# First-layer cross attention in steps of two key blocks, with four column groups for the denominators

## The edit

- The loop goes over 6 steps of two key blocks instead of 12 blocks. A step computes four score chunks, then all values and denominators of the step before, in one go. A fourth buffer holds the exponentials.
- Row scores are issued singly: one behind each score chunk, the rest of the step's seven behind the values. Maxima rows use two banks instead of three.
- The denominators use four column groups of 32 columns and 224 query rows each, instead of two of 64 and 448. Their result is copied as 128x224 and inverted, and two products with a selection matrix spread the reciprocals over the rows (in step 5 of the next sequence). The reciprocal moves behind the last maximum.
- The context goes to its place unnormalized and is multiplied there, from PSUM.
- The rotated keys stay in the load buffer, and GpSimd copies them to a single buffer of values. The rotation is spread over four steps.
- ScalarE copies the keys' transposes between the exponentials of step 0.

```diff
@@ -30,9 +30,11 @@
 H = 16
 LK, DC, DCQ = 1500, 64, 192
 KP, KC = 125, 12
+STEPS = KC // 2
 HALFQ = DCQ // 2
 MROW = 96
 NQ = H * S
+QUART = NQ // 4
...
-    b_pt = sb("b_pt", [KP, 3, NQ])
-    b_sum = sb("b_sum", [KP, NQ])
-    b_ones = sb("b_ones", [KP, DC])
+    b_pt = sb("b_pt", [KP, 4, NQ])
     b_kv = sb("b_kv", [KP, 2, KC, DC])
+    b_kvr = sb("b_kvr", [KP, KC, DC])
     b_rope = sb("b_rope", [KP, 2, KC, DC])
     b_tmp = sb("b_tmp", [KP, KC, DC])
-    b_kvr = sb("b_kvr", [KP, 2, KC, DC])
+    b_sum = sb("b_sum", [KP, NQ])
     cursor[0] = feat_base
     b_khi = sb("b_khi", [128, 2, KC * KP], F32R)
...
-    b_rs = sb("b_rs", [128, CHUNK])
+    b_sel = sb("b_sel", [128, 2, 128])
+    b_ones = sb("b_ones", [KP, 32])
     cursor[0] = xn_base
-    b_cs = sb("b_cs", [128, CHUNK])
+    b_ds = sb("b_ds", [128, QUART])
+    b_rec = sb("b_rec", [128, QUART])
...
@@ -647,40 +652,41 @@
         query_rest(H // 2 - 1, 7)
 
 
-        def maxima(b, j, done=None):
+        def keys_rest(b, j):
             for r in range(3):
                 dve.wait_ge(b_ktev.sem, b_ktev.at(3 * b + r + 1))
                 part = slice(4 * KP * r, 4 * KP * r + 4 * KP)
                 v.tensor_tensor(b_klo[0:DC, j, part], ps[0:DC, r, 0:4 * KP], b_khi[0:DC, j, part].bitcast(F32),
                                 ALU.subtract).then_inc(b_klev.sem, 1)
-            for c in range(8):
-                if c == 2 and done is not None:
-                    outputs(done)
-                for u in range(3):
-
-                    dve.wait_ge(b_rmm.sem, b_rmm.at(30 * b + 3 + 3 * c + u + 1))
-                    v.tensor_reduce(b_mx3[:, j, c, u:u + 1], ps[0:TILE, u, 0:4 * KP], AX.X, ALU.max
-                                    ).then_inc(b_mxd.sem, 1)
+
+        def maxima(b, j):
+            for k in range(24):
+                dve.wait_ge(b_rmm.sem, b_rmm.at(29 * b + 3 + k + 1))
+                v.tensor_reduce(b_mx3[:, j, k // 3, k % 3:k % 3 + 1], ps[0:TILE, k % 3, 0:4 * KP], AX.X, ALU.max
+                                ).then_inc(b_mxd.sem, 1)
             dve.wait_ge(b_mxd.sem, b_mxd.at(24 * (b + 1)))
             v.tensor_reduce(b_mx[:, j, :], b_mx3[:, j, :, :], AX.X, ALU.max).then_inc(b_mxc.sem, 1)
 
         def outputs(b):
 
-            dve.wait_ge(b_oev.sem, b_oev.at(b + 1))
             dve.wait_ge(b_dev.sem, b_dev.at(b + 1))
-            v.reciprocal(b_rs[:], b_rs[:]).then_inc(ch.sem, ch.one())
-            dve.wait_ge(ch.sem, ch.all())
-            v.tensor_tensor(q_ctx[:, :, bass.ds(S * b, S)], b_cs[:].rearrange("p (i s) -> p i s", s=S),
-                            b_rs[:].rearrange("p (i s) -> p i s", s=S), ALU.mult).then_inc(b_nrm.sem, 1)
-
+            v.reciprocal(b_rec[:], b_ds[:]).then_inc(b_rcp.sem, 1)
+            dve.wait_ge(b_spr.sem, b_spr.at(b + 1))
+            mine = q_ctx[:, :, bass.ds(S * b, S)]
+            v.tensor_tensor(mine, mine, ps[:, 0, 0:CHUNK].rearrange("p (i s) -> p i s", s=S), ALU.mult
+                            ).then_inc(b_nrm.sem, 1)
+
+        keys_rest(0, 0)
         maxima(0, 0)
         dve.wait_ge(xn_rdy.sem, xn_rdy.at(2 * NT))
+        keys_rest(1, 1)
         maxima(1, 1)
...
@@ -960,54 +966,53 @@
         queries_out(H // 2 - 1, True)
 
 
-        def keys_out(nb, nj):
-            if not (isinstance(nb, int) and nb == 0):
+        def keys_out(nb, nj, r):
+            if r == 0 and not (isinstance(nb, int) and nb <= 1):
                 act.wait_ge(b_st.sem, b_st.at(2 * KC * (nb - 1)))
-            for r in range(3):
-                act.wait_ge(b_rmm.sem, b_rmm.at(30 * nb + r + 1))
-                for e in range(2):
-                    ins = copy(b_khi[64 * e:64 * e + 64, nj, 4 * KP * r:4 * KP * r + 4 * KP],
-                               ps[0:DC, r, 0:4 * KP])
-                ins.then_inc(b_ktev.sem, 1)
+            act.wait_ge(b_rmm.sem, b_rmm.at(29 * nb + r + 1))
+            for e in range(2):
+                ins = copy(b_khi[64 * e:64 * e + 64, nj, 4 * KP * r:4 * KP * r + 4 * KP], ps[0:DC, r, 0:4 * KP])
+            ins.then_inc(b_ktev.sem, 1)
 
         def rows_out(nb, nj):
-            for r, n in enumerate((3, 3, 2)):
-                act.wait_ge(b_rmm.sem, b_rmm.at(30 * nb + 27 + r + 1))
-                nc.scalar.activation(b_q[MROW:MROW + 1, nj, 3 * TILE * r:3 * TILE * r + n * TILE], ps[0:1, r, 0:n * TILE],
+            for r in range(2):
+                act.wait_ge(b_rmm.sem, b_rmm.at(29 * nb + 27 + r + 1))
+                nc.scalar.activation(b_q[MROW:MROW + 1, nj, CHUNK * r:CHUNK * r + CHUNK], ps[0:1, 1 + r, 0:CHUNK],
                                      ACT.Copy, scale=-1.0).then_inc(b_row.sem, 1)
 
         def exps(b, c):
-            if c >= 3 or not (isinstance(b, int) and b == 0):
-                act.wait_ge(b_pv.sem, b_pv.at(KC * b + c - 2))
-                act.wait_ge(b_two.sem, b_two.at(KC // 2 * b + (c - 1) // 2))
+            n = STEPS * b + c // 2
+            if c % 2 == 0 and not (isinstance(n, int) and n < 2):
+                act.wait_ge(b_pv.sem, b_pv.at(n - 1))
+                act.wait_ge(b_two.sem, b_two.at(n - 1))
             for g in range(2):
                 act.wait_ge(b_st.sem, b_st.at(2 * KC * b + 2 * c + g + 1))
-                nc.scalar.activation(b_pt[:, c % 3, CHUNK * g:CHUNK * g + CHUNK], ps[0:KP, 3 + (2 * c + g) % 3, 0:CHUNK],
+                nc.scalar.activation(b_pt[:, c % 4, CHUNK * g:CHUNK * g + CHUNK], ps[0:KP, 3 + (2 * c + g) % 3, 0:CHUNK],
                                      ACT.Exp).then_inc(b_exp.sem, 1)
 
         def context_out(b):
 
-            act.wait_ge(b_pv.sem, b_pv.at(KC * (b + 1)))
+            act.wait_ge(b_pv.sem, b_pv.at(STEPS * (b + 1)))
+            copy(q_ctx[:, :, bass.ds(S * b, S)], ps[:, 6, 0:CHUNK].rearrange("p (i s) -> p i s", s=S)
+                 ).then_inc(b_oev.sem, 1)
+            act.wait_ge(b_den.sem, b_den.at(STEPS * (b + 1)))
             if not (isinstance(b, int) and b == 0):
-                act.wait_ge(b_nrm.sem, b_nrm.at(b))
-            copy(b_cs[:], ps[:, 6, 0:CHUNK]).then_inc(b_oev.sem, 1)
-
-        def denominators_out(b):
-
-            act.wait_ge(b_den.sem, b_den.at(KC // 2 * (b + 1)))
-            copy(b_rs[:], ps[:, 7, 0:CHUNK]).then_inc(b_dev.sem, 1)
+                act.wait_ge(b_rcp.sem, b_rcp.at(b))
+            copy(b_ds[:], ps[:, 7, 0:QUART]).then_inc(b_dev.sem, 1)
 
         def sequence(b, nb, nj):
-            for c in range(KC):
-                exps(b, c)
-                if c == 0 and not (isinstance(b, int) and b == 0):
+            for u in range(STEPS):
+                exps(b, 2 * u)
+                if u == 0 and nb is not None:
+                    keys_out(nb, nj, 0)
+                if u == 1 and not (isinstance(b, int) and b == 0):
                     context_out(b - 1)
-                if c == 1 and not (isinstance(b, int) and b == 0):
-                    denominators_out(b - 1)
-                if nb is not None and c == 10:
+                if u == 5 and nb is not None:
                     rows_out(nb, nj)
-                if nb is not None and c == 1:
-                    keys_out(nb, nj)
+                exps(b, 2 * u + 1)
+                if u == 0 and nb is not None:
+                    keys_out(nb, nj, 1)
+                    keys_out(nb, nj, 2)
 
 
...
-                p.tensor_tensor(kv, kv, b_rope[:, 0, :, :], ALU.mult).then_inc(ch.sem, ch.one())
-
-        def prepare(nb, nj):
-            kv = b_kv[:, nj, :, :]
-            pool.wait_ge(ch.sem, ch.all())
-            if not (isinstance(nb, int) and nb == 0):
-                pool.wait_ge(b_pv.sem, b_pv.at(KC * (nb - 1)))
-            p.tensor_tensor(b_kvr[:, nj, :, :], kv, b_tmp[:], ALU.add).then_inc(b_kvr_rdy.sem, 1)
+                p.tensor_tensor(kv, kv, b_tmp[:], ALU.add).then_inc(b_kvt.sem, 1)
+
+        def turn_queries(nb, nj):
             p.tensor_copy(b_q[0:DC, nj, :].rearrange("p (g i s) -> p g i s", g=2, s=S),
                           q_all[0:DC, :, bass.ds(S * nb, S)].rearrange("p (i g) s -> p g i s", g=2)
                           ).then_inc(b_q_rdy.sem, 1)
 
-        def pair_sum(b, k):
-
+        def keep_values(b, j):
+
+            pool.wait_ge(b_kvt.sem, b_kvt.at(b + 1))
+            if not (isinstance(b, int) and b == 0):
+                pool.wait_ge(b_pv.sem, b_pv.at(STEPS * b))
+            pool.sem_inc(pool_passed.sem, 1)
+            p.tensor_copy(b_kvr[:], b_kv[:, j, :, :]).then_inc(b_kvc.sem, 1)
+
+        def pair_sum(b, u):
+
+            n = STEPS * b + u
             for g in range(2):
                 half = slice(CHUNK * g, CHUNK * g + CHUNK)
-                pool.wait_ge(b_exp.sem, b_exp.at(2 * KC * b + 4 * k + 3 + g))
-                if g == 0 and (k or not (isinstance(b, int) and b == 0)):
-                    pool.wait_ge(b_den.sem, b_den.at(KC // 2 * b + k))
-                ins = p.tensor_tensor(b_sum[:, half], b_pt[:, 2 * k % 3, half], b_pt[:, (2 * k + 1) % 3, half], ALU.add)
+                pool.wait_ge(b_exp.sem, b_exp.at(4 * n + 3 + g))
```

(241 more changed lines are left out.)

## The computation

```python
kv_r = _apply_rope(kv_c, sin_k[None], cos_k[None])
q_r = jnp.einsum('bshq,hqr->bhsr', q_big, W_qr)
k_r = jnp.einsum('bld,hdr->bhlr', kv_r, W_kr)
scores = jnp.einsum('bhsr,bhlr->bhsl', q_r, k_r)
attn = jax.nn.softmax(scores, axis=-1)
ctx_c = jnp.einsum('bhsl,bld->bhsd', attn, kv_r)
```

## The kernel as it stood

| | |
|---|---|
| time, median of 3 runs | 3068.62 us |
| the profiled execution, and its span | 3061.68 us, 3059.9 us |
| TensorE (PE) busy over the span | 2728.4 us (89%) |
| VectorE (DVE), GpSimd (POOL), ScalarE (ACT) busy | 1739.1, 1405.6, 1239.0 us |
| from 1000 to 1400 us, inside this stage: PE, DVE, POOL, ACT busy | 387.83, 207.87, 210.50, 183.25 of 400 us |
| granted TensorE clock there | 1.00 of full |
| one sequence of the 32, read between the same instruction of two sequences | 1200.60 to 1238.59 us: 37.99 us |

### Its profile

The page is one execution under the profiler, slowest core; times in us unless marked ns, Lnnn a source line. Parts: engine busy times, 40 slices in busy tenths (PEclk is TensorE's granted clock), DMA queues, the critical chain, the costliest instruction groups (busy, mean ns, idle before and its releaser), DMA issues. The chain is left out here.

```text
span 3059.9 us, 53141 instructions
## 1 busy us (share of the span) xinstructions
PE 2728.4 (89%) x16744; PEld 1741.6 (57%) x16744; DVE 1739.1 (57%) x2614; ACT 1239.0 (40%) x2386; POOL 1405.6 (46%) x1166
## 2 busy tenths in 40 slices
PE   3358999899999999999999999989988849999997
PEld 1114666444444444444444455467766638888887
DVE  4997666555555555555555523256645556666665
ACT  3112111344444444444444421134434426666654
POOL 0462455455555555555555420024425526566664
PEclk8568999799999999999999999999979959999999
DMA  2351100000000000000000020000000015565554
GB/s 67 99 144 37 27 24 18 31 11 10 10 10 10 10 10 10 10 10 10 10 10 10 0 63 1 0 2 0 0 1 1 0 35 161 154 168 153 167 161 138
DMA packets 88649, 137.16 MB, mean 45 GB/s; under 512 B 14790, under 2 KB 63286, under 8 KB 88599
## 3 DMA queue, kind: packets, MB, share of 16 engines
q1 hardware_dynamic: 88598, 136.49, 16.0%
HBM read 134.14 MB, written 2.31 MB: 45 GB/s over the span
## 5 line engine op out<-in xcount | busy, mean ns | idle before, releaser
L1240 POOL TENSOR_TENSOR b_sum<-b_pt 125x448 f32<-125x448 f32 x384 | 430.2, 1140 | 603.4 <-PE ps L1509 584.2
L985 ACT ACTIVATE b_pt<-ps 125x448 f32<-125x448 f32 x768 | 372.7, 542 | 567.1 <-PE ps L1530 564.6
L662 DVE TENSOR_REDUCE b_mx<-ps 112x1 f32<-112x500 f32 x768 | 469.1, 669 | 182.3 <-PE ps L1499 182.3
L1539 PE MATMUL ps<-b_pt,b_kvr 125*64 125x448 f32 x1536 | 374.1, 566 | 0.0
L1528 PE MATMUL ps<-q_all,b_khi 128*125 (+1 forms) x768 | 301.5, 393 | 5.7 <-ACT b_pt L985 5.3
L1499 PE MATMUL ps<-b_khi,b_q 96*112 96x500 f32 x768 | 271.4, 436 | 32.9 <-DVE b_mx L662 19.5
L1530 PE MATMUL ps<-b_q,b_klo 128*125 128x448 f32 x768 | 281.5, 367 | 0.0
L654 DVE TENSOR_TENSOR b_klo<-ps,b_khi 64x500 fp32r<-64x500 f32 x96 | 64.4, 671 | 378.1 <-ACT b_khi L872 378.1
L1333 POOL TENSOR_TENSOR e_gulo<-e_wgu,e_guhi 128x512 fp32r<-128x512 f32 x136 | 192.0, 1412 | 172.4 <-ACT e_guhi L872 170.5
L1499 PEld LDWEIGHTS ps<-b_khi,b_q 96*112 96x112 f32 x768 | 123.7, 177 | 235.7 <-DVE b_mx L662 135.0
L1805 PE MATMUL ps<-e_xhi,e_guhi 128*128 (+1 forms) x544 | 201.0, 370 | 10.4 <-issue 10.4
(11 more groups left out here) (238 smaller groups left out, 5165.8 us busy)
## 6 DMA issues: line engine op xcount, KB each, us to landing
e_wgu<-in_W_exp SPq DMA_DIRECT2D x136, 256.0 KB, 2.8
e_tw<-route_rows SPq DMA_DIRECT2D x136, 224.0 KB, 3.4
e_wd<-in_W_exp SPq DMA_DIRECT2D x136, 128.0 KB, 2.5
b_kv<-in_ctx SPq DMA_DIRECT2D x32, 375.0 KB
m_bb<-bc_rows SPq DMA_DIRECT2D x16, 672.0 KB, 6.7
m_cc<-bc_rows SPq DMA_DIRECT2D x16, 672.0 KB, 4.7
a_wq<-in_Wq SPq DMA_DIRECT2D x16, 128.0 KB, 2.1
a_wo<-in_Wo_T SPq DMA_DIRECT2D x16, 128.0 KB, 2.2
```

The lines of the kernel that those rows point to most:

```text
L662: v.tensor_reduce(b_mx3[:, j, c, u:u + 1], ps[0:TILE, u, 0:4 * KP], AX.X, ALU.max).then_inc(b_mxd.sem, 1)
L985: nc.scalar.activation(b_pt[:, c % 3, CHUNK * g:CHUNK * g + CHUNK], ps[0:KP, 3 + (2 * c + g) % 3, 0:CHUNK], ACT.Exp).then_inc(b_exp.sem, 1)
L1240: ins = p.tensor_tensor(b_sum[:, half], b_pt[:, 2 * k % 3, half], b_pt[:, (2 * k + 1) % 3, half], ALU.add)
L1539: ins = mm(ps[64 * g:64 * g + 64, 6, 0:CHUNK], b_kvr[:, j, c, :], b_pt[:, c % 3, CHUNK * g:CHUNK * g + CHUNK], start=c == 0, stop=c == KC ...
```

## Expected

TensorE, busy for 387.83 of 400 us, was taken to bound the stage. Terms of 2.6 + 1.8 + 1.3 - 0.85 - 0.6 = 4.25 us a sequence, 136 us over 32 sequences, gave 2932 us, between 2880 and 2990 us.

## On the chip

Faster: a run takes 4.3% less time than it did.

The changed kernel takes 2936.99 us (median of 4 runs, 2928.26 to 2940.4), against 3067.12 us (4 runs) of the kernel before on the same chip: ratio 0.9571, 95% interval 0.9548 to 0.9594. The profiled execution has a span of 2926.4 us, against 3059.9 us before: 133.5 us less.

A forecast was written before the change was run, and what follows sets the result against it.

The forecast's parts named there:

- Changes between full-width and column-tiled products: On TensorE, six of twelve excursions into column-tiled products go, at about 0.3 us each: 1.8 us a sequence saved.
- Denominators in four column groups: On TensorE, four groups with half the columns need about half of 0.85 us, six times: 2.6 us a sequence saved.
- spreading: On TensorE, spreading the reciprocals adds four matmuls of 224 columns: an estimated 0.85 us a sequence lost.
- single row scores: On TensorE, issuing them singly removes nearly all 1.0 us of waits, mostly on maxima, and some slow triples: 1.3 us a sequence.
- new waits: Around step 0, from key copies between exponentials and the values' copy before a pair sum: 0.6 us a sequence allowed.
- the rival for a slower kernel: Small buffers stall TensorE at every sequence boundary by 6 us instead of 0.6: about 3105 us; chance of slower 0.07.

## Review

### Why the prediction was right, though two of its terms were off

The main cause: on TensorE, which bounds this stage, a sequence became 4.25 us shorter (38.02 to 33.77 us), which is 136 us over 32 sequences; the time fell from 3067.12 to 2936.99 us (ratio 0.9571, 0.9548 to 0.9594). Putting back four parts (two column groups for the denominators, values in two parts, bunched row scores, the reciprocal between the maxima) restored 38.02 us a sequence and 3072.05 us. The forecast was 2932 us by 4.25 us a sequence. That the sum was met is luck in part: two terms were off by 1.2 and 1.1 us, in opposite directions.

- **Changes between full-width and column-tiled products: 1.8 us predicted for six fewer, confirmed.** An excursion is a stay in column-tiled products between full-width ones. With the values issued in two parts in five steps, the kernel took 2996.12 us, 1.91 us a sequence more. Of this, 0.57 us is a new wait on the low parts of the keys (what rounding left of them); the five excursions cost 0.27 us each in the mean, and 0.34 us in the three that disturb no other wait. The size read from the trace before was 0.3 us. The Trainium skill, "TensorEngine Tiling (Array Packing)", Key Properties, says that changing the tiling mode drains TensorE. The run agrees in so far as each way there and back has a price, about 0.3 us; that a drain is what it pays for, no run here shows.
- **Denominators in four column groups: 2.6 us predicted, less 0.85 us for spreading; 0.54 us came.** The products themselves shrank: with two groups put back they take 5.11 us a sequence, with four 2.98 us, 2.13 us less. Spreading cost 0.70 us. What the prediction left out is that the values run in 64 columns and the denominators now in 32: eight value products hold TensorE 1.66 us in front of 32 columns and 1.56 us in front of 64, which gives back 0.60 us a sequence. The last 0.29 us is in the scores, most of it a wait of the key transposes on the multiplication that reads their bank. The kernel with two groups took 2957.88 us, only about 26 us more than the changed one (17 us by its sequences). This step failed in size: it took "about half" for what came down to 58%, and it left out the new change of tiling that the products bring. The same rule of the Trainium skill bears on it: the two-group denominators share the tiling of the values, and there the 0.1 us is absent.
- **Waits of TensorE: 1.3 us predicted from single row scores, less 0.6 us for new waits; about 1.8 us came, and mostly not from single row scores.** 1.8 us is what remains of 4.25 us beside 0.54 us and six excursions at 0.3 us or a little more, and the waits in the two traces give the same. Before, seven of the eight groups of row scores waited for no maximum, and a triple took 0.77 us. The eighth came behind the reciprocal and the multiplication, which held VectorE for 3.6 us in the middle of the maxima:

```profile
1217.45 2.94 DVE L671 RECIPROCAL b_rs<-b_rs 128x448 f32<-128x448 f32 x1
1220.54 0.63 DVE L673 TENSOR_TENSOR q_ctx<-b_cs,b_rs 128x448 f32 x1
1221.08 3.60 DVE L662 TENSOR_REDUCE b_mx<-ps 112x1 f32<-112x500 f32 x6
...
1220.23 0.92 PE L1509 MATMUL ps<-b_sum,b_ones 125*64 125x448 f32 x4
1221.81 1.65 PE L1499 MATMUL ps<-b_khi,b_q 96*112 96x500 f32 x3 [0.66 <-DVE b_mx L662]
1223.30 0.37 PE L1528 MATMUL ps<-q_all,b_khi 128*125 x1
```

From the denominators to the next score this takes 3.07 us, against 1.62 us where nothing waits: about 1.44 us a sequence. The list of TensorE's waits before, from 1000 to 1400 us (in total, times, longest), has two more:

```profile
PE ps L1499 <- DVE b_mx L662: 6.5, 10, 0.7
PE ps L1499 <- DVE b_klo L654: 1.8, 10, 0.2
PE ps L1528 <- ACT b_pt L985: 1.7, 10, 0.2
```

By starts they cost 0.43 us, on the low parts of the keys, and 0.44 us, of a score on an exponential that came behind six key copies of 3.57 us on ScalarE. Both are gone after, and 0.48 us of short waits on maxima came in: 1.83 us in all. That the first comes of the reciprocal's place is borne out by a run: with the row scores still single and the reciprocal alone, by now of 1.55 us, put back in front of the eighth maximum, the kernel took 2977.2 us, 1.24 us more a sequence. No run puts back the other two; that the key copies between exponentials and the later start of the row scores removed them is read from the traces only.

- **Single row scores spare seven a step most of their waits.** Bunched as three and four, the kernel took 2987.45 us, 1.60 us more a sequence: a step's fourth row score in a row waits for a bank. The kernel before had no four in a row, so this is a loss that the change avoids, not a gain over before.
- **New waits at the sequence boundary, the rival for a slower kernel: not there.** From 1000 to 1400 us, the list of waits shows TensorE waiting for no other engine. The key copies, the single buffer of values and the pair sums are all in time. A short wait that came, about 0.2 us a sequence, is that of the key transposes: they start 0.43 us behind the score in front of them, and 0.20 us with two column groups, where the multiplication does not read their bank.

So neither fewer changes of tiling nor fewer waits carry the gain alone. The removed tiling changes (about 1.9 us) and the removed waits (about 1.8 us, most of it the reciprocal's place) have about equal parts, and the four column groups, which look like the largest step, add 0.54 us. With all four parts put back together, the time of before returned (3072.05 us), though through partly other waits.

### What to carry to other kernels

On an engine that runs in order and is nearly full, add up starts and not busy times: a change of tiling showed as 0.1 us here and there around three instructions, in no row of its own. When a product is moved to narrower column groups, price the change to and from the tiling of its neighbours; here that, the spreading and a new wait took back three quarters of the gain (2.13 us shrank to 0.54 us). And an engine that is busy for 55% of the time can still set the pace through a ring of three buffers: its seven maxima take 4.2 us of a step of 5.75 us. Put a long instruction behind such a burst and not inside it (1.24 us for 1.55 us of reciprocal), and spread the work singly where a step has more of it than there are buffers. To find which instruction is behind a wait, look at the one place in the sequence where it occurs, and not at its total.

### What the runs showed that I had not expected

- Value products in 64 columns cost 0.1 us more in front of products in 32 columns than in front of 64, although both follow closely (1.66 against 1.56 us for eight).
- GpSimd's copy of the values, 125x768, took 0.82 us by the profile, less than half of its add of the same size (1.83 us), so the copy that the change adds was cheap:

```profile
L1230 POOL TENSOR_TENSOR b_kv<-b_kv,b_tmp 125x768 f32<-125x768 f32 x32 | 58.5, 1829 | 0.2
...
L1243 POOL COPY b_kvr<-b_kv 125x768 f32<-125x768 f32 x32 | 26.3, 823 | 80.3 <-PE ps L1565 72.9 <-issue 7.4
```
